# A vision tower on one core: the recurrence's first gathers issued beside the experts, and its steps reordered

### What does this kernel compute?

```python
y_tok = ybuf[idx, pos_g] * (prb * kept)[:, None]          # each token's expert row, weighed
h = h + y_tok
...
xp = jnp.einsum('tbi,hi->tbh', _layernorm(h), W_ih) + b_ih + b_hh
def step(h, xp_t):                                         # one step is one image, all tokens at once
    h_new = jnp.tanh(xp_t + h @ W_hh.T)
    return (h_new, h_new)
_, hiddens = jax.lax.scan(step, h0, xp)
h = h + hiddens
... _layernorm(h) ...                                      # what the slice attention reads
```

### What does the change do?

The 100 gathers of the first two pairs are issued by GpSimd in `experts`, once the first 32 steps have stored their rows, into a buffer of their own that lives through both stages. The recurrence's other 300 gathers use eight buffers in place of four. The two logarithms of a pass become one activation over both variances, and so do the two exponentials. VectorE's hidden sum moves to the next pass, ahead of the residual sum, and the weighing of the rows to the front of the pass; TensorE's transposes back to tokens and its two variances change places with their neighbours. Clearing the semaphores moves with the stages.

```diff
-        sent = m.sems(" ".join(f"sent{u}" for u in range(LT)))
+        sent = routed.sent
+        m.starts += routed.starts
...
+        self.sent = m.sems("sent0 sent1 sent2 sent3")
+        self.got = m.sems("got0 got1 got2 got3 got4 got5 got6 got7")
+        self.early_in, = m.sems("early_in")
+        self.starts = m.starts
+
+
+class Early:
+
+
+    def __init__(self, nc, ctx):
+        self.pairs = 2
+        self.row = Mem(nc, ctx, "Q").sb("row", [128, self.pairs, CHUNKS, 2, D])
...
+            @block.gpsimd
+            def _(pool):
+                pool.wait_ge(index_done, 1)
+                for u in range(LY):
+                    pool.wait_ge(y_out[u], 16 * len(range(u, STEPS, LY)))
+                for n in range(early.pairs):
+                    for c in range(CHUNKS):
+                        for b in range(2):
+                            i = 2 * n + b
+                            pool.indirect_dma_start(
+                                out=early.row[:, n, c, b], out_offset=None, in_=yb[0:STEPS * STEP],
+                                in_offset=bass.IndirectOffsetOnAxis(ap=routed.gi[:, c, i:i + 1], axis=0)).then_inc(early_in, 16)
+                pool.wait_ge(early_in, 16 * 2 * CHUNKS * early.pairs)
...
+        FIRST = early.pairs * J
...
-        LR, LH = 4, 3
+        LR, LH = 8, 3
...
-            return 16 * sum(2 * len(tiles(k)) for k in range(n % LR, n + 1, LR))
+            return 16 * sum(2 * len(tiles(k)) for k in range(n, FIRST - 1, -LR))
...
-                for n in range(N):
-                    after(pool, sc_done, n - LR + 1)
+                for n in range(FIRST, N):
+                    if n >= FIRST + LR:
+                        pool.wait_ge(sc_done, n - LR + 1)
...
-                    after(pe, yk_done, min(n - 4, N))
+                    after(pe, yk_done, n - 5)
...
-                    after(pe, ln2_done, n)
+                    after(pe, ln_done, n + 3)
...
-                    after(pe, x_done, min(n + 5, N))
+                    after(pe, x_done, min(n + 6, N))
...
-                    at(turn_y, t - 5)
                     at(turn_rows, t)
                     at(center_in, t)
+                    at(turn_y, t - 5)
                     at(inputs, t - 1)
                     at(center_out, t - 3)
                     at(first_hidden, t - 1)
                     at(second_hidden, t - 2)
+                    at(variance, t)
                     at(variance_out, t - 3)
-                    at(variance, t)
...
-                def log_in(n):
-                    act.wait_ge(var_done, n + 1)
-                    after(act, y_done, n)
-                    A(r[:, 0:wide(n)], pv[:, 0:wide(n)], ACT.Ln, bias=eps[:]).then_inc(ln_done, 1)
-
-                def root_in(n):
-                    act.wait_ge(ln_done, n + 1)
-                    A(r[:, 0:wide(n)], r[:, 0:wide(n)], ACT.Exp, scale=-0.5).then_inc(r_done, 1)
-
-                def log_out(n):
-                    act.wait_ge(var2_done, n + 1)
-                    after(act, yn_done, n)
-                    A(r2[:, 0:wide(n)], pv2[:, 0:wide(n)], ACT.Ln, bias=eps[:]).then_inc(ln2_done, 1)
-
-                def root_out(n):
-                    act.wait_ge(ln2_done, n + 1)
-                    A(r2[:, 0:wide(n)], r2[:, 0:wide(n)], ACT.Exp, scale=-0.5).then_inc(r2_done, 1)
+                def both(t):
+                    first, last = 0 <= t - 1 < N, 0 <= t - 4 < N
+                    return slice(0 if first else W, W + wide(t - 4) if last else wide(t - 1))
+
+                def logs(t):
+                    if t - 1 < N:
+                        act.wait_ge(var_done, t)
+                    if t >= 4:
+                        act.wait_ge(var2_done, t - 3)
+                    after(act, y_done, min(t - 1, N))
+                    after(act, yn_done, t - 4)
+                    A(roots[:, both(t)], means[:, both(t)], ACT.Ln, bias=eps[:]).then_inc(ln_done, 1)
+
+                def roots_of(t):
+                    act.wait_ge(ln_done, t)
+                    A(roots[:, both(t)], roots[:, both(t)], ACT.Exp, scale=-0.5).then_inc(r_done, 1)
...
-                    at(log_in, t - 1)
-                    at(log_out, t - 4)
-                    at(root_in, t - 1)
-                    at(root_out, t - 4)
+                    if t:
+                        logs(t)
+                        roots_of(t)
...
-                    dve.wait_ge(got[n % LR], gathered(n))
...
-                    TT(scaled[:, 0:k], row[n % LR][:, 0:k], bc(prob[:, c:c + k, i:i + 2].unsqueeze(3), [128, k, 2, D]),
+                    if n < FIRST:
+                        rows = early.row[:, n // J, c:c + k]
+                    else:
+                        dve.wait_ge(got[n % LR], gathered(n))
+                        rows = row[n % LR][:, 0:k]
+                    TT(scaled[:, 0:k], rows, bc(prob[:, c:c + k, i:i + 2].unsqueeze(3), [128, k, 2, D]),
...
-                    dve.wait_ge(r2_done, n + 1)
+                    dve.wait_ge(r_done, n + 4)
...
+                    at(weigh, t)
+                    at(add_hidden, t - 3)
+                    at(add_experts, t)
                     at(tokens, t - 5)
-                    at(weigh, t)
-                    at(add_experts, t)
                     at(normed_in, t - 1)
                     at(normed_out, t - 4)
-                    at(add_hidden, t - 2)
```

More of the change, by code:

```diff
@@ L1363, in __init__, with experts @@
         self.amat, self.bmat = m.sb("amat", [128, 128]), m.sb("bmat", [128, SH // 2, D])
-def experts(nc, a, lg, ohd, exd, xb, yb, keepp, fixed, routed):
+def experts(nc, a, lg, ohd, exd, xb, yb, keepp, routed, early, fixed):
     with ExitStack() as ctx:
@@ L1390, in experts @@
         loads_in, = m.sems("loads_in")
+        early_in = routed.early_in
         (ones_done, tot_done, inc_done, gap_done, dif_done, own_done, sel_done, slot_done, pos_done, move_done, moved_done,
@@ L1660, in _, with image_recurrence @@
                         shares(n)
-def image_recurrence(nc, a, yb, routed, keepp, h1, h3, y4, y4t):
+def image_recurrence(nc, a, yb, routed, early, keepp, h1, h3, y4, y4t):
     with ExitStack() as ctx:
@@ L1681, in image_recurrence @@
         x = [m.sb(f"x{u}", [128, W]) for u in range(3)]
-        sq, r, y, sq2, r2 = (m.sb(n, [128, W]) for n in ("sq", "r", "y", "sq2", "r2"))
+        sq, y, sq2, roots = m.sb("sq", [128, W]), m.sb("y", [128, W]), m.sb("sq2", [128, W]), m.sb("r", [128, 2 * W])
+        r, r2 = roots[:, 0:W], roots[:, W:2 * W]
         h = [m.sb(f"h{u}", [128, W]) for u in range(2)]
@@ L1686, in image_recurrence @@
         hid = [m.sb(f"hid{u}", [128, TP]) for u in range(2)]
-        pt, pv, pc2, pv2 = (m.ps(n, [128, W]) for n in ("pt", "pv", "pc2", "pv2"))
+        pt, pc2, means = m.ps("pt", [128, W]), m.ps("pc2", [128, W]), m.ps("pv", [128, 2 * W])
+        pv, pv2 = means[:, 0:W], means[:, W:2 * W]
         pc = [m.ps(f"pc{u}", [128, W]) for u in range(2)]
@@ L1690, in image_recurrence @@
         consts, tables, ready = m.sems("consts tables ready")
-        got = m.sems(" ".join(f"got{u}" for u in range(LR)))
+        got = routed.got
         h_in = m.sems(" ".join(f"h_in{u}" for u in range(LH)))
@@ L1694, in image_recurrence @@
         (sc_done, tr_done, x_done, cen_done, sq_done, var_done, ln_done, r_done, y_done, ih_done, ha_done, ta_done,
-         hb_done, tb_done, h_done, cen2_done, sq2_done, var2_done, ln2_done, r2_done, yn_done, yo_done, ty_done, yk_done) = m.sems(
+         hb_done, tb_done, h_done, cen2_done, sq2_done, var2_done, yn_done, yo_done, ty_done, yk_done) = m.sems(
             "sc_done tr_done x_done cen_done sq_done var_done ln_done r_done y_done ih_done ha_done ta_done "
-            "hb_done tb_done h_done cen2_done sq2_done var2_done ln2_done r2_done yn_done yo_done ty_done yk_done")
+            "hb_done tb_done h_done cen2_done sq2_done var2_done yn_done yo_done ty_done yk_done")
         CN = 16
@@ L2576, in program @@
             return
-        experts(nc, a, lg, ohd, exd, xb, yb, keepp, fixed, routed)
-        if upto == "C":
-            return
[L2580 to L2590, removed]
+        h3 = scratch("h3", (PAIRS, 128, TP))
+        y4 = scratch("y4", (PAIRS, 128, TP))
+        y4t = scratch("y4t", (PAIRS, 128, CHUNKS, 128))
+        with ExitStack() as gathers:
+            early = Early(nc, gathers)
+            experts(nc, a, lg, ohd, exd, xb, yb, keepp, routed, early, fixed)
+            if upto == "C":
+                return
+            image_recurrence(nc, a, yb, routed, early, keepp, h1, h3, y4, y4t)
+        if upto == "D":
+            return
+        slice_attention(nc, a, h3, y4, y4t, out, fixed)
 def kernel(**inputs):
```

### Where does the old version spend its time?

One profiled execution on the slowest core, in us unless ns is written; L12 is line 12 of the kernel. 1 busy time (PEld: TensorE's weight loads), 2 busy tenths in 40 slices (PEclk: granted clock), 3 DMA queues, 4 the chain that ended last, 5 costly groups with the idle time before them and its releaser, 6 DMA issues. The chain is left out here.

```text
span 3767.6 us, 72299 instructions
## 1 busy us (share of the span) xinstructions
PE 3103.3 (82%) x26624; PEld 1807.1 (48%) x26624; DVE 2523.9 (67%) x3576; ACT 2134.5 (57%) x3116; POOL 2201.1 (58%) x1391
## 2 busy tenths in 40 slices
PE   7999999698888988639993666666768999999997
PEld 5777777455555555314441222222224555555555
DVE  7888888588888888428761333333367777777772
ACT  5676676487777777304442555555644455444552
POOL 7877877226888888730005455555156676666761
PEclk9999999899999999759996888878889999999998
DMA  1111111101222221125552233332211222121211
GB/s 41 41 41 36 41 41 36 57 28 56 64 64 63 64 64 52 34 104 150 151 150 60 86 97 98 101 92 88 89 51 34 60 56 56 53 58 48 68 50 43
DMA packets 244723, 251.12 MB, mean 67 GB/s; under 512 B 80429, under 2 KB 168342, under 8 KB 243994
## 3 DMA queue, kind: packets, MB, share of 16 engines
q1 hardware_dynamic: 210282, 202.52, 17.9%
q0 software_dynamic: 25600, 26.01, 2.8%
q10 hardware_dynamic: 8496, 17.97, 1.3%
HBM read 128.58 MB, written 117.80 MB: 65 GB/s over the span
## 5 line engine op out<-in xcount | busy, mean ns | idle before, releaser
L1762 POOL DMA_INDIRECT D_row<-yb,P_gi x400 | 381.2, 953 | 644.0 <-DMA D_prob<-keepp 351.6
L635 POOL DMA_INDIRECT xb<-B_yt,P_gi x400 | 522.9, 1307 | 117.5 <-issue 116.4
L2373 POOL TENSOR_TENSOR E_w<-E_w,E_rs 128x1024 f32<-128x1024 f32 x200 | 380.4, 1902 | 309.0 <-DVE E_rs L2296 309.0
L191 POOL TENSOR_TENSOR A_kmask<-A_ksb,A_pack_a 128x3584 f32<-128x3584 f32 x56 | 356.4, 6365 | 152.7 <-ACT A_ksb L338 152.7
L2367 POOL TENSOR_TENSOR E_hs<-E_w 128x512 f32<-128x512 f32 x200 | 255.1, 1275 | 78.2 <-ACT E_w L2255 78.2
L2255 ACT ACTIVATE E_w<-E_w 128x1024 f32<-128x1024 f32 x200 | 211.4, 1057 | 131.6 <-DVE E_w L2288 129.1
L2280 DVE TENSOR_REDUCE E_mx<-E_lg 128x16 f32<-128x1024 f32 x188 | 223.2, 1187 | 71.1 <-PE E_lg L2104 70.3
L1930 DVE TENSOR_TENSOR D_h<-D_x,D_hid 128x512 f32<-128x512 f32 (+1 forms) x56 | 35.6, 636 | 337.5 <-ACT D_hid L1869 248.3
L420 DVE COPY A_vbd<-A_v 128x512 f32<-128x512 f32 x392 | 248.8, 679 | 15.7 <-PE A_v L278 15.5
L2104 PE MATMUL E_lg<-S_wxs,E_ya 64*128 64x512 f32 x752 | 224.0, 670 | 16.2 <-DMA E_ya<-y 8.5
L2251 ACT ACTIVATE E_ob<-E_o 128x128 f32<-128x128 f32 (+1 forms) x187 | 51.8, 277 | 322.0 <-PE E_o L2146 300.1
(11 more groups left out here) (325 smaller groups left out, 7477.7 us busy)
## 6 DMA issues: line engine op xcount, KB each, us to landing
R_xs<-xb SPq DMA_DIRECT2D x64, 256.0 KB, 2.7
yb<-R_ys SPq DMA_DIRECT2D x64, 256.0 KB, 2.0
B_x<-h SPq DMA_DIRECT2D x25, 512.0 KB, 4.3
h<-B_hh SPq DMA_DIRECT2D x25, 512.0 KB
A_xg<-in_xw SPq DMA_DIRECT2D x56, 224.0 KB, 3.0
h<-A_res ACTq DMA_DIRECT2D x56, 224.0 KB, 2.0
R_pack_w<-in_pack_x SPq DMA_DIRECT2D x64, 193.5 KB, 2.7
D_hx<-h SPq DMA_DIRECT2D x48, 256.0 KB
```

What stands on the lines that cost most here:

```text
L191: nc.gpsimd.tensor_tensor(kmask[i % 2][:], bc(ksb[i % 2][:].unsqueeze(2), [128, J, H, Q]), bc(head_of_row[:].unsqueeze(1).unsqueeze(3), [1 ...
L635: pool.indirect_dma_start(out=xb, out_offset=bass.IndirectOffsetOnAxis(ap=routed.gi[0:k, c, b:b + 1], axis=0), in_=yt[c % LT][0:k, D * row ...
L1762: pool.indirect_dma_start(out=row[n % LR][:, k, b], out_offset=None, in_=yb, in_offset=bass.IndirectOffsetOnAxis(ap=idx[:, c, i:i + 1], ax ...
L2373: TT(w3, w3, bc(rs[g % 3][:].unsqueeze(2), [128, 2 * SH, G]), ALU.mult).then_inc(w_done, 1)
```

### How long did it take before?

| what | value |
|---|---|
| median of 3 runs | 3754.03 us (3746.62 to 3765.64) |
| profiled execution: its own time, and its span | 3769.41 us, 3767.6 us |
| busy over the span: PE, DVE, ACT, POOL | 3103.3, 2523.9, 2134.5, 2201.1 us |
| granted TensorE clock, mean of the span | 0.913 |
| from the first to the last row weighing of the recurrence | 2011.3 to 2707.8 us |

### What was predicted before the run?

The prediction saw the recurrence of the image pairs losing about 200 us while gathers run. Gains of 50 + 12 + 20 + 35, less 15, made about 100 us: 3655 us forecast, between 3580 and 3730.

### Faster or slower?

New time over old: 1.0211, so slower.

The changed kernel takes 3840.05 us (median of 9 runs, 3818.54 to 3846.43) against 3758.18 us before (10 runs): a ratio of 1.0211, 95% interval 1.0187 to 1.0236. It is slower by 2.1%.

The account below looks back on a forecast made before the run.

Parts of the forecast that it names:

- 15 us for expert steps that are delayed by the gathers beside them: Expert stage: allowance set against the gains, 15 us, for expert steps slowed by the early gathers issued beside them.
- If the 200 us of delay go with the number of gathers: Recurrence: about 200 us lost while gathers run, assumed proportional to their number, so moving 100 of 400 removes 50 us.
- 50 us of delay: Recurrence: a quarter of the about 200 us lost while gathers run, expected to leave with 100 of 400 gathers.
- 12 us of waits for rows: Recurrence: half of VectorE's three waits for gathered rows, 24.3 us in all, counted as gained.
- The gain from the joined activations, 20 us: Recurrence: one activation of 1.06 us replaces two of 0.64, twice a step: 0.4 us, about 20 us in all.
- the order, 35 us: Recurrence: the hidden sum, a step later, no longer stops the next rows; 0.6 us a step, 35 us.
- the largest wait: Recurrence: VectorE's wait before the hidden sum, 337.5 us over 56 steps, said to delay the next step's rows.
- The way to the other side: Experts and recurrence: gathers delay experts 50 us, eight buffers increase delay, joined logarithm costs 1 us a step; about 3800 us.

### Why was the prediction wrong?

The prediction was 3655 us, some 100 us faster; measured were 3840 us against 3758 before, 2.1% slower. The main cause is that GpSimd's 100 indirect gathers, issued back to back for 125 us beside the expert steps, hold those steps up almost wholly: in that stretch TensorE did 30.0 us of work, where it did 124.3 before. The last expert output is copied out at 2112.2 us in place of 1990.4, 122 us later. With the same gathers spaced three to an expert step the copy came at 2004.3 us and the kernel took 3749.6 us, 90 us less than with the change as it stands and level with the kernel before (ratio 1.0018, 0.9971 to 1.0066). With 100 plain copies of the same size in place of the gathers (they fetch other rows than the ones needed) the kernel took 3696 us (issued by SyncE) and 3708 us (issued by GpSimd), 1.2 to 1.5% less than before: so much the rest of the change is worth where its early rows cost the experts nothing.

- **"15 us for expert steps that are delayed by the gathers beside them."** This is the term of the sum that failed most; it measured 122 us. GpSimd was idle in that stage and the other engines' work does not need it, so I took its time as nearly free. But TensorE's results reach the other engines late while gathers are issued. Plain copies of as many bytes, by SyncE or, at one every 0.53 us, by GpSimd, left the stage's end at 1987 us, so it is neither the amount of traffic nor GpSimd's DMA queue in itself, but the gathers' indirect form or their scattered rows; the two were not tried apart.
- **"If the 200 us of delay go with the number of gathers."** They do not. I had found 200 us lost in the recurrence beside its 400 gathers and took 0.5 us for each; that was an average over gathers that four buffers held back. For 100 gathers the expert stage lost 122 us back to back, about 62 us in runs of twelve and 15 us in groups of three: 1.2, 0.6 and 0.15 us each. In these three kernels what counts is how long GpSimd goes on without a pause.
- **The gain in the recurrence from the early rows, 50 us of delay and 12 us of waits for rows.** About right: with the early gathers alone taken out of the changed kernel, the stretch from the experts' last copy to the slice attention's first load took 775.7 us, with them 704.0, so 72 us. The second pair, which runs with no gather beside it, took 59.1 us for seven steps; the pairs with gathers took 86 to 90.
- **The gain from the joined activations, 20 us, and from the order, 35 us.** Wrong in sign as a sum. These two alone, with four buffers and no early gathers, made the kernel slower by 0.86% (0.56% to 1.17%), some 30 us. Between the profiled executions, which are 20 us apart, the recurrence lost 16 us (768.2 against 751.9) and the stage behind it 7, at a granted clock of 0.94 in place of 0.95; the stages ahead gained 4. The joined logarithm took 1.03 us as reckoned, where two of 0.64 stood. VectorE's waiting for the hidden sum fell from 337.5 to 220.9 us, and the same time came back ahead of the residual sum and of the token copy (142.6 to 261.2 us). I took the largest wait for a cause, but VectorE only stood there, in program order, until others were done (248.3 of the 337.5 us until ScalarE's tanh). That the work was late because of TensorE's late results is argued, not shown. Why the new order is slower rather than even was not settled; its two parts were not tried one by one.
- **Eight buffers.** They allow some 60 gathers back to back at the recurrence's start. When no rows had come early, the first seven steps took 135 us with eight buffers and 95 us with four. In the changed kernel the first pair had its rows lying ready and still took 94.9 us from its first weighing to its last, against 59.1 for the seven steps of the second pair, while 58 gathers for later pairs were issued beside it: a part of the stall was only moved. In the kernel's time without early gathers (3800 us with eight and 3790 us with four) the two can't be told apart.
- **The way to the other side** that I named, to 3800 us (gathers that delay the expert steps by 50 us, denser gathers with eight buffers, a joined logarithm that waits), is in the main what happened, with 122 us for its 50. The chance of 0.08 that I gave to slower was too low for a mechanism that the 200 us of unexplained delay had already shown.

Put together, 122 and some 30 us lost and 72 gained make 80 us; 82 were measured. The parts come from different kernels, so this compares sizes and no more. What in an indirect gather delays TensorE's results is open; no run here takes one apart.

### What carries over to other kernels?

An idle GpSimd is not a free place for indirect gathers: look at what TensorE's consumers wait for while they run, and when a whole stage slows with the gathers, ask for their density before their number. Moved beside other work, gathers should be spaced by waits on that work (three to a 4.8 us step cost some 15 us here where a hundred in a row cost 122). A gather whose rows are in a known order is better a plain copy, which cost the expert steps nothing here.

### What did the runs show of the hardware?

- Indirect gathers of 128 rows of 256 bytes, one every 1.25 us: within some 10 us the other engines began to get TensorE's results late, and from some 55 us on one release came every 11.2 us. The gathers themselves did not slow (median 944 ns, in the expert stage and in the recurrence alike).
- Plain copies of the same size by GpSimd, one every 0.53 us: expert steps at 4.81 us, TensorE busy for 55.0 of 55 us.
- GpSimd's indirect DMAs that write rows of the same size to HBM, in the gated memory (the same code in both kernels): 295 between 900 and 1500 us, one every 2.0 us on average, and TensorE busy for 537.3 of 600 us with the change. At that pace they do not stop it; no run spaces them more closely.
- After a run of twelve gathers, the last issued at 1914.3 us, the steps were back at 4.8 us from 1929.2 us on; after the run of 100 (last issue 1965.9 us) releases were late until 1981 us.
